# Cutting GpSimd's split and slot parts into four pieces, and moving ranks and spread into a step's down products

**Profiler page.** One profiled execution on the slowest core, in us unless ns is written; L12 is line 12 of the kernel. 1 busy time (PEld: TensorE's weight loads), 2 busy tenths in 40 slices (PEclk: granted clock), 3 DMA queues, 4 the chain that ended last, 5 costly groups with the idle time before them and its releaser, 6 DMA issues.

```text
span 307.9 us, 6593 instructions
## 1 busy us (share of the span) xinstructions
PE 283.7 (92%) x2126; PEld 264.9 (86%) x2126; DVE 195.4 (63%) x323; ACT 138.4 (45%) x243; POOL 110.4 (36%) x96
## 2 busy tenths in 40 slices
PE   8439985899999999999999999999999999999993
PEld 2328873799999999998999899999999899999993
DVE  1027426268786757687777776766778777876621
ACT  2222455364644544545454544635364636355500
POOL 6033572716160808080807070625243434220000
PEclk9997999599999999999999999999999999999998
DMA  7999408997566473736373737282837373621122
GB/s 268 350 408 406 125 17 184 208 214 230 164 181 197 98 235 85 267 89 246 98 245 85 256 85 252 78 240 67 233 110 239 96 195 91 193 67 39 36 77 60
DMA packets 43357, 52.43 MB, mean 170 GB/s; under 512 B 7617, under 2 KB 38721, under 8 KB 40866
## 3 DMA queue, kind: packets, MB, share of 16 engines
q0 software_dynamic: 4128, 27.76, 27.1%
q1 hardware_dynamic: 37730, 21.23, 26.0%
q10 hardware_dynamic: 1440, 2.59, 2.4%
HBM read 18.65 MB, written 8.39 MB: 88 GB/s over the span
## 4 chain that ended last, share of the span: by engine, by line
PE 83%; DMA 6%; ACT 3%; DVE 2%; issue 2%; POOL 1%; SPq 1%; POOLq 0%; ACTq 0%; DVEq 0%
PE bank L825 56%; PE bank L758 16%; PE bank L724 7%; DMA sort_consts<-sort_consts_dram 6%; PE bank L745 3%; DVE h L606 1%; POOL xt_lo L326 1%; ACT h_split L406 1%; ACT xt_hi L406 1%; PE bank L701 1%; DVE ag L585 1%; ACT silu L449 1%; ACT ag_hi L406 0%; PE bank L714 0%; POOL ag_lo L330 0%
## 5 line engine op out<-in xcount | busy, mean ns | idle before, releaser
L825 PE MATMUL bank<-h_split,down_t 128*128 128x256 f32 (+1 forms) x1408 | 185.9, 285 | 0.7 <-issue 0.6
L825 PEld LDWEIGHTS bank<-h_split,down_t 128*128 128x128 f32 (+1 forms) x1408 | 175.5, 191 | 5.5 <-issue 5.3
L611 DVE TENSOR_TENSOR h_split<-h,h_split 128x512 fp32r<-128x512 f32 x96 | 88.5, 922 | 38.1 <-ACT h_split L406 38.1
L406 ACT ACTIVATE h_split<-h 128x512 fp32r<-128x512 f32 (+2 forms) x97 | 58.2, 600 | 82.7 <-DVE h L606 78.7
L606 DVE TENSOR_TENSOR h<-silu,bank 128x512 f32<-128x512 f32 x96 | 61.4, 639 | 36.4 <-ACT silu L449 35.5
L337 POOL TENSOR_TENSOR w_slot<-w,slot_mask 128x1024 fp32r<-128x1024 f32 x15 | 28.7, 1913 | 131.2 <-DVE w L600 131.2
L449 ACT ACTIVATE silu<-bank 128x512 f32<-128x512 f32 x96 | 53.3, 556 | 45.9 <-PE bank L758 45.9
L326 POOL TENSOR_TENSOR xt_lo<-x_ring,xt_hi 128x1024 fp32r<-128x1024 f32 x16 | 39.1, 2444 | 16.7 <-ACT xt_hi L406 16.7
L619 DVE SCALAR_TENSOR_TENSOR x_ring<-bank,down_scale,x_ring 128x256 f32<-128x256 f32 x64 | 30.5, 476 | 8.3 <-PE bank L825 8.3
L758 PE MATMUL bank<-w,ag_lo 128*128 128x256 f32 (+1 forms) x154 | 25.3, 283 | 0.1
L758 PEld LDWEIGHTS bank<-w,ag_lo 128*128 128x128 f32 (+1 forms) x154 | 21.1, 188 | 0.6 <-issue 0.6
(11 more groups left out here) (85 smaller groups left out, 194.9 us busy)
## 6 DMA issues: line engine op xcount, KB each, us to landing
ag_lo<-ag_all POOLq DMA_DIRECT2D x7, 1376.0 KB, 7.1
ag_hi<-ag_all POOLq DMA_DIRECT2D x6, 1376.0 KB, 7.4
x_ring<-x_in_dram SPq DMA_DIRECT2D x120, 64.0 KB, 2.1
out_dram<-x_ring SPq DMA_DIRECT2D x120, 64.0 KB, 2.0
h_split<-w_gu_dram POOLq DMA_DIRECT2D x3, 1024.0 KB, 13.5
down_t<-w_down_dram POOLq DMA_DIRECT2D x4, 704.0 KB, 24.3
ag_all<-ag_hi SPq DMA_DIRECT2D x6, 344.0 KB, 6.8
ag_all<-ag_lo SPq DMA_DIRECT2D x6, 344.0 KB, 6.4
```

What stands on the lines that cost most here:

```text
L406: return nc.scalar.activation(dst, src, ACT.Copy)
L611: nc.vector.tensor_tensor(split_part(g, 1, c), used(h, s % 2, c), split_part(g, 0, c), ALU.subtract).then_inc(lo_ready, 1)
L825: last = nc.tensor.matmul(y_ps[q % 2], down_t[0:size, c, n, :], h_split[0:size, g % 2, part, n, :], start=start, stop=stop)
```

**Timings so far.**

| what | before |
|---|---|
| median of 3 runs | 309.56 us |
| the profiled execution, its own time | 309.95 us |
| its span | 307.9 us |
| PE busy | 283.7 us (92%) |
| DVE busy | 195.4 us (63%) |
| ACT busy | 138.4 us (45%) |
| POOL busy | 110.4 us (36%) |
| mean granted TensorE clock | 0.981 |
| share of PE in the chain of waits | 83% |

**Task.**

```python
# x (128, 32, 512) f32, ids (128,) in 3..7
Bx  = einsum('bni,bri->bnr', x, B[ids])
t   = einsum('bnr,bor->bno', Bx, A[ids])
gate = t @ (gate_w * gate_s).T
up   = t @ (up_w * up_s).T
h   = silu(gate) * up
out = x + h @ (down_w * down_s).T
```

**Patch.**

`x_low` subtracts in four pieces of 256 columns instead of one of 1024, `part_slots` multiplies in four pieces, one for each slot; the semaphore is raised by the last piece, as before. In the steps of groups 1 to 15 the slice of down products is cut in two, 7 first and 7 or 8 behind; the ranks (step 0) and the spread (step 2) now stand between the halves. The loading of the next route moves ahead of the slice.

```diff
--- before.py
+++ after.py
@@ -38,6 +38,7 @@
 SR = HALVES * R
 UW = 2 * SR
 SPREAD_AFTER = 3
+PIECES = 4
 SLICES = (15, 15, 15, 15, 14, 14)
 
 IOTA, KEY_ROW, COLS = 0, P, 2 * P
@@ -323,7 +324,11 @@
 
             def x_low(g):
                 pool.wait_ge(xt_hi_ready, g + 1)
-                nc.gpsimd.tensor_tensor(xt_lo[:, :], x_slot(g), xt_hi[:, :], ALU.subtract).then_inc(xt_split, 1)
+                piece = XW // PIECES
+                for n in range(PIECES):
+                    at = slice(n * piece, (n + 1) * piece)
+                    last = nc.gpsimd.tensor_tensor(xt_lo[:, at], x_slot(g)[:, at], xt_hi[:, at], ALU.subtract)
+                last.then_inc(xt_split, 1)
 
             def ag_low(n):
                 pool.wait_ge(ag_hi_ready, n + 1)
@@ -332,11 +337,11 @@
 
             def part_slots(g):
                 par = g % 2
-                mask = slot_mask[:, :, g * PER:(g + 1) * PER].unsqueeze(3).to_broadcast([P, SLOTS, PER, TOK])
                 pool.wait_ge(w_copied, g + 1)
-                nc.gpsimd.tensor_tensor(w_slot[:, par, :, :].rearrange("p s (j t) -> p s j t", j=PER),
-                                        by_batch(w[:, par, :]).unsqueeze(1).to_broadcast([P, SLOTS, PER, TOK]),
-                                        mask, ALU.mult).then_inc(parts_ready, 1)
+                for slot in range(SLOTS):
+                    mask = slot_mask[:, slot, g * PER:(g + 1) * PER].unsqueeze(2).to_broadcast([P, PER, TOK])
+                    last = nc.gpsimd.tensor_tensor(by_batch(w_slot[:, par, slot, :]), by_batch(w[:, par, :]), mask, ALU.mult)
+                last.then_inc(parts_ready, 1)
 
             copied_slots = [pool.alloc_register("slot_of_b"), pool.alloc_register("slot_of_ag")]
 
@@ -865,14 +870,16 @@
                     gate_up(g, c, route)
                     if g == 1 and c < 2:
                         select(4 + c)
+                    if c == NS - 1 and g + 2 < NG:
+                        load_route(g + 2)
+                    first = SLICES[c] // 2
+                    down(g - 1, done, first)
                     if g + 1 < NG:
                         if c == 0:
                             down_ranks(g + 1, route_of(g + 1))
                         if c == 2:
                             spread_u(g + 1, route_of(g + 1))
-                    if c == NS - 1 and g + 2 < NG:
-                        load_route(g + 2)
-                    down(g - 1, done, SLICES[c])
+                    down(g - 1, done + first, SLICES[c] - first)
                     done += SLICES[c]
             down(NG - 1, 0, len(DOWN))
```

**Outcome.** Faster: a run takes 0.9% less time than it did.

| what | before | after |
|---|---|---|
| median | 308.81 us (4 runs, 308.0 to 309.63) | 305.61 us (4 runs, 304.53 to 306.27) |
| ratio to before, 95% interval | | 0.991 (0.988 to 0.9939) |
| profiled execution, own time / span | 309.95 / 307.9 us | 306.27 / 304.2 us |
| PE / POOL busy | 283.7 / 110.4 us | 281.9 / 134.8 us |
| DVE busy | 195.4 us | 178.6 us |

What follows compares the result with a forecast made beforehand. TensorE was taken to set the time, hardly idling from 100 us on, so only short gaps could be won: 14 groups x 0.41 = 5.7 us, counted at 70%, 4 us, giving 305.6 us, range 302.5 to 309.5 us.

Steps and rivals of the forecast that it cites:

- two gaps: In each group TensorE loses 0.20 us ahead of gate and up products waiting for `h`, and 0.21 us ahead of the ranks.
- group 1: Its ranks waited 0.3 us for GpSimd before; this was to add a little to the gain.
- First step: At VectorE's low part of `h_split`: pieces let VectorE in between, `h` comes over a microsecond earlier, the 0.20 us gap closes.
- Second step: At the ranks behind their branch, 0.21 us late: seven down products queued ahead should mostly close that gap.
- Third step: On GpSimd: pieces add 0.54 us per operation, later spread about 0.5 us; split ends near 170.0, ranks about 170.2.
- the strongest way to slower: GpSimd's pieces delay `xt_lo`; TensorE waits about 0.5 us net in each of 13 groups, 316 us; slower has chance 0.12.

**Why the prediction was right, and where it was not.**

**The time.** 305.6 us was forecast, with a range of 302.5 to 309.5 us; measured were 305.61 us against 308.81 us before (ratio 0.991, 0.988 to 0.9939), and 303.44 us against 308.26 us in later runs (0.9862). The forecast sum, two gaps of 0.41 us together in each of 14 groups counted at 70%, 4 us, was of the right size: over 13 groups the gaps were 1.79 us (ahead of step 0's gate and up products) and 2.33 us (ahead of the ranks), 4.1 us in all, and fell to 0.35 and 0.11 us. That is 3.7 us. The median timed gains were 3.2 and 4.8 us. That the forecast lay so near them was in part luck. Two things that it had as small or not at all pulled against each other: group 1, ahead of these 13, was shorter by 1.3 and 1.6 us in the two traces of the change, where "a little" was forecast, and it was as short with only the ranks moved; and a stop of TensorE near the end cost 2.9 and 0.6 us. The two gaps did not stand in every group either: before, TensorE waited for `h` in nine of the 13.

**The main cause** is who comes first, GpSimd or VectorE. Before, VectorE's low part of `h_split` started 0.05 us behind GpSimd's split of x and took 2.89 us instead of 0.69 us, and TensorE waited 0.22 us for the `h` held up by it in seven of 13 groups, and under 0.1 us in two more. Moving only the spread seven down products later, with GpSimd's operations whole and the ranks in their old place, brought the split behind the low part: this took 0.91 us, both gaps fell (to 0.24 and 0.14 us in sum), a plain group took 14.9 us instead of 15.4 us, and the kernel 304.85 us (ratio 0.9892, 0.9859 to 0.9926). The full change has the same 14.9 us. In its two traces VectorE was first in eight and in nine of these nine groups, mostly by 1.2 us, and the low part took 0.77 us. With only the ranks moved GpSimd stayed first by 0.05 us in all nine, and TensorE still waited in seven of them. "SBUF — State Buffer" in the Trainium skill (Who interferes with whom) says that a VectorE instruction with two SBUF inputs and a GpSimd instruction that reads SBUF contend, and that "Issue order, not op shape, decides who blocks". These traces agree in both directions: 2.39 us for the split and 2.89 us for the low part when GpSimd is first, 2.85 us and 0.91 us when VectorE is.

**First step: the pieces let VectorE in between, so the first gap closes.** The gap closed, but not by this way, and the pieces were not needed. With them alone, TensorE's order being that of before, the sum of the gaps ahead of step 0 fell from 1.79 to 0.29 us and the kernel took 305.32 us (0.9918, 0.9889 to 0.9947). But in each of the nine groups VectorE's low part then started 0.37 us ahead of the split: the four slot parts took 2.34 us instead of 1.91 us, and the split began later. So there too it was the order of the two that changed. With the new order of TensorE alone and whole operations the gaps closed as well (0.36 us), at 303.39 us, where the full change took 303.44 us beside it. On top of the order the pieces bring nothing that can be measured. I had worked out that the later spread delays GpSimd by 0.5 us (it was 0.4 us against the low part) and that its pieces cost time, and booked both as a cost only; that both change who comes first is what I missed.

**Second step: the ranks' delay is their branch, and seven queued down products hide it.** This step failed. Before, the delay (0.1 to 0.47 us) stood only in groups that had also waited for `h` just before; in those that had not, with a branch there too, it was 0.01 us at most. With the spread moved alone, the ranks' branch still stands behind four gate and up products, and the delay is 0.01 us. So it was a consequence of the same wait: the branch costs nothing unless TensorE has just stood. How much of the delay behind such a wait is the branch's own is not shown. Queued products do hide it where the wait stays: with the ranks alone moved, the step 0 gaps kept 1.57 us of 1.79 us and the ranks lost 0.34 us instead of 2.33 us, at 306.13 us (0.9926). So one cause was counted as two; the sum was right because one cure takes both.

**Third step: GpSimd pays, and its margin is nearly used.** The direction was right. The slot parts went from 1.91 to 2.34 us, 0.43 us against an estimated 0.54 us, and to 2.79 us in most groups, where VectorE has a turn in them; the split, with VectorE's turns, went from 2.39 to 3.3 us. In the full change the split ended 0.4 us ahead of the ranks in most plain groups, where it had been 2.1 us before and 0.2 us was forecast. With the pieces in the old order, where the ranks come seven products sooner and VectorE takes more turns, the split took 3.72 us and TensorE did wait for it, 0.12 us in each of eight groups. So the strongest way to slower, that TensorE waits about 0.5 us in each group for GpSimd's split, was real, but small, and the new order takes it away.

**What was not foreseen.** TensorE stopped in the late group, which holds the last ranks and spread: that group took 15.8 to 18.1 us in the traces of the change and of its parts, against 15.2 and 15.3 us in the two traces of before. In one trace the stop was 1.7 us and the granted clock fell to 0.81 in those 5 us, so 2.9 us of the gain were given back; in the second trace of the same kernel it was 0.9 us. No semaphore ends that wait. Shorter stops of 0.4 to 1.2 us also appear once in the middle of most traces, those of before included. No run changed anything to test the cause, and it stays open, but the records of the DMA queues point at TensorE's instructions. All eight traces have 12 stops of about 0.4 us and more from 90 us on. In 11 of them TensorE went on 1.4 to 1.6 us after a 16 KB packet of the instruction queue (q8) had ended, in the twelfth 1.8 us; such packets are mostly 3 to 8 us apart. The longest stop ended at 266.60 us, its packet at 265.04 us. "Runtime: NRT & Kernel Launch" in the Trainium skill (Instruction fetch mechanics) says that a taken branch to a page not yet held makes the engine wait for a fetch; the times of the packets fit a wait for instructions, and no run here shows whether a branch brought it about.

**What to carry to other kernels.**

Where a VectorE operation on two SBUF tiles takes four times its usual length, look at what GpSimd started just before it, and first try to let the two swap their order by moving a small producer, which cost nothing here; cutting the GpSimd operation lets VectorE in too, but lengthens it. And when a change works, look in the trace whether it worked by the way expected: here the pieces closed the gap by making GpSimd later. Before two gaps in a row are put down to two causes, sort the groups into those with the first gap and those without: if the second is missing wherever the first is, test for one cause. And a second trace of the kernel before is cheap: it shows which differences between two traces belong to the change.

**What the runs showed of the hardware.**

- A 0.4 us shift of GpSimd's chain against VectorE's was enough to turn 2.89 + 2.39 us into 0.91 + 2.85 us for the same pair of operations.
- A 128x1024 fp32 operation of GpSimd cut in four took 0.43 us more (1.91 to 2.34 us), 0.14 us for each further instruction; VectorE gets in between the pieces: a low part that started 0.10 us behind a cut split took 1.19 us, and 2.81 us when it started 0.14 us behind a whole one.
- TensorE's stops without a semaphore ended 1.4 to 1.8 us after the end of a 16 KB packet of the instruction queue in all 12 cases; that it waited for instructions is likely and not tested.
- The landing of one small input at the start differed by 2.9 us between two executions of the same kernel (21.7 and 18.8 us), nearly as much as the first measured gain of 3.2 us.
